# The bias of the output weights added to the residual by VectorE, at the end of a step, in place of GpSimd

## The edit

The function `residual` moves from GpSimd's program to VectorE's. There it is called in every step after the sums of the softmax (and, in steps 1 to 14, after the mean and variance of the group before). In the last step it stands right after the sums, before the additions of the output product of group 14. The operation, its shape and its data stay the same. GpSimd keeps the layer norm's small operations.

```diff
             pool.iota(type_iota[:, :], pattern=[[1, NT]], base=0, channel_multiplier=0,
                       allow_small_or_imprecise_dtypes=True).then_inc(const_ready, 1)
 
-            pool.wait_ge(wo_b_loaded, 16)
             pool.wait_ge(const_ready, 6)
-
-            def residual(i, o):
-
-                s = o % 2
-                pool.wait_ge(res_loaded[s], 16 * (i + o // 2 + 1))
-                pool.tensor_tensor(x_res[:, s, :, :], x_res[:, s, :, :],
-                                   wo_bias[:, :].unsqueeze(1).broadcast_to((P, T, D)),
-                                   ALU.add).then_inc(x_res_ready, 1)
...
-            residual(0, 0)
-            residual(0, 1)
             layer_norm(0, 0)
-            residual(0, 2)
             layer_norm(0, 1)
             with pool.Fori(0, (GROUPS - 4) // 2) as i:
-                for o in (2, 3):
-                    residual(i, o + 1)
-                    layer_norm(i, o)
-            residual(0, GROUPS - 1)
+                layer_norm(i, 2)
+                layer_norm(i, 3)
             layer_norm(0, GROUPS - 2)
             last_scales(GROUPS - 1)
...
+            def residual(i, o):
+
+                s = o % 2
+                if o == 0:
+                    dve.wait_ge(wo_b_loaded, 16)
+                dve.wait_ge(res_loaded[s], 16 * (i + o // 2 + 1))
+                dve.tensor_tensor(x_res[:, s, :, :], x_res[:, s, :, :],
+                                  wo_bias[:, :].unsqueeze(1).broadcast_to((P, T, D)),
+                                  ALU.add).then_inc(x_res_ready, 1)
...
                         for t in range(T):
                             tile_stats(i, o - 1, t)
                         mean_variance(i, o - 1)
+                    residual(i, o)
                 else:
 
                     softmax_sums(i, o)
+                    residual(i, o)
                     for t in range(T - 1):
                         add_residual(i, o - 1, t)
                         if t == 0:
```

## The computation

```python
adj = dep_type_matrix != 0
dep_emb = dep_emb_table[dep_type_matrix]
hi_t = (x @ W1h)[:, :, None] + dep_emb @ W1d + W1_b
hj_t = (x @ W2h)[:, None] + dep_emb @ W2d + W2_b
A = softmax(where(adj, sum(hi_t * hj_t, -1), -1e9), axis=2)
h_syn = relu((A @ x) @ gcn_w + gcn_b)
out = layernorm(x + h_syn @ Wo_w + Wo_b)
```

## Where the time went without the edit

| | before |
|---|---|
| median of 3 runs | 399.72 us (399.42 to 400.02) |
| the profiled execution's own time | 397.69 us |
| span of the profiled execution | 395.4 us |
| PE busy | 380.1 us (96%) |
| DVE busy | 298.1 us (75%) |
| ACT busy | 142.0 us (36%) |
| POOL busy | 81.7 us (21%) |
| POOL, x_res <- x_res, wo_bias | 16 times, 56.5 us in all, mean 3536 ns |
| chain that ended last, PE / DVE | 84% / 6% |
| granted PE clock, mean | 0.983 |

### One profiled run, no edit

One profiled execution on the slowest core, in us unless ns is written; L12 is line 12 of the kernel. 1 busy time (PEld: TensorE's weight loads), 2 busy tenths in 40 slices (PEclk: granted clock), 3 DMA queues, 4 the chain that ended last, 5 costly groups with the idle time before them and its releaser, 6 DMA issues.

```text
span 395.4 us, 10154 instructions
## 1 busy us (share of the span) xinstructions
PE 380.1 (96%) x3961; PEld 344.4 (87%) x3961; DVE 298.1 (75%) x671; ACT 142.0 (36%) x260; POOL 81.7 (21%) x81
## 2 busy tenths in 40 slices
PE   8996799999999999999999999999999999999993
PEld 7685589898989999898989999898989999898993
DVE  0687879778696959779595968869595968868495
ACT  2355133424334243423425243423424242433324
POOL 0003400402204040402204050401304050310404
PEclk9899699999999999999999999999999999999998
DMA  6999204442726072352717063262607154222204
GB/s 176 213 208 279 38 20 66 127 115 81 161 74 164 0 165 74 104 134 80 159 44 177 18 151 88 85 154 80 159 15 175 48 136 103 81 81 82 80 3 159
DMA packets 60979, 43.07 MB, mean 109 GB/s; under 512 B 42911, under 2 KB 60833, under 8 KB 60961
## 3 DMA queue, kind: packets, MB, share of 16 engines
q1 hardware_dynamic: 60960, 42.82, 44.9%
HBM read 30.23 MB, written 12.58 MB: 108 GB/s over the span
## 4 chain that ended last, share of the span: by engine, by line
PE 84%; DVE 6%; SPq 5%; DMA 2%; issue 1%; POOL 1%; ACT 0%; POOLq 0%; DVEq 0%
PE turn L989 48%; PE wide L989 24%; PE ps_score L1052 6%; PE wide L1096 5%; SPq L281 2%; DVE xT_lo L662 2%; DMA adj_sb<-in_adj 2%; DVE stats L738 1%; DVE y L729 1%; SPq L278 1%; SPq L263 1%; PE ps_score L1096 0%; SPq L275 0%; SPq L268 0%; DVE probT L676 0%
## 5 line engine op out<-in xcount | busy, mean ns | idle before, releaser
L812 DVE TENSOR_TENSOR xw<-turn,xw_bias 128x385 f32<-128x385 f32 x64 | 35.6, 558 | 57.3 <-PE turn L989 57.3
L375 POOL TENSOR_TENSOR rstd<-var_eps,minus_half 128x4 f32<-128x4 f32 x15 | 15.3, 1021 | 270.5 <-DVE var_eps L749 270.5
L989 PE MATMUL turn<-wo_hi,h_hi 128*128 128x384 f32 x192 | 67.6, 352 | 0.1
L989 PE MATMUL turn<-gw_hi,xT_hi 128*128 128x386 f32 x192 | 65.2, 340 | 0.0
L989 PE MATMUL turn<-gw_lo,xT_hi 128*128 128x386 f32 x192 | 65.2, 340 | 0.0
L989 PE MATMUL turn<-gw_hi,xT_lo 128*128 128x386 f32 x192 | 65.1, 339 | 0.0
L989 PE MATMUL turn<-wo_hi,h_lo 128*128 128x384 f32 x192 | 64.4, 335 | 0.0
L989 PE MATMUL turn<-wo_lo,h_hi 128*128 128x384 f32 x192 | 64.4, 335 | 0.0
L365 POOL TENSOR_TENSOR x_res<-x_res,wo_bias 128x1536 f32<-128x1536 f32 x16 | 56.5, 3536 | 35.4 <-DMA x_res<-in_x 34.9
L989 PE MATMUL wide<-xT_hi,g_hi 128*128 128x512 f32 x144 | 58.4, 405 | 4.3 <-DVE xT_lo L662 4.2
L483 ACT ACTIVATE yT<-wide,u_col 128x512 f32<-128x512 f32 x48 | 32.8, 688 | 78.7 <-PE wide L989 78.7
(11 more groups left out here) (97 smaller groups left out, 561.7 us busy)
## 6 DMA issues: line engine op xcount, KB each, us to landing
x_res<-in_x SPq DMA_DIRECT2D x16, 768.0 KB, 4.6
x_in<-in_x SPq DMA_DIRECT2D x60, 192.0 KB, 4.3
out<-y SPq DMA_DIRECT2D x14, 768.0 KB, 5.7
adj_sb<-in_adj SPq DMA_DIRECT2D x4, 512.0 KB, 8.7
out<-y SPq DMA_DIRECT2D x8, 192.0 KB, 1.9
w_d<-in_L_gnn_W_w SPq DMA_DIRECT2D x6, 192.0 KB, 2.9
y<-in_x SPq DMA_DIRECT2D x4, 192.0 KB, 8.2
gcn_raw<-in_L_gnn_gcn_w SPq DMA_DIRECT2D x1, 576.0 KB, 7.4
```

What stands on the lines that cost most here:

```text
L375: pool.tensor_tensor(rstd[:, s, :], var_eps[:, :], minus_half[:, :], ALU.pow).then_inc(ln_step, 1)
L812: dve.tensor_tensor(xw[:, t, 0:D + 1], turn[t][:, 0:D + 1], xw_bias[:, :], ALU.add).then_inc(xw_ready, 1)
L989: mm = pe.matmul(dst, lhs, rhs, start=(k == 0 and n == 0), stop=(k == K - 1 and n == 2))
```

## Expected

TensorE was taken to bound the kernel in the steady steps (84% of the chain of waits). The terms -7.4 + 1.0 + 1.75 gave about -4.7 us, or 395.0 us, with a range of 393.4 to 397.2 us.

## Timing with the edit

Run time went down by 1.3%.

The kernel after takes 393.63 us (median of 4 runs, 392.86 to 395.13), the kernel before, run beside it, 399.57 us (median of 4, 397.31 to 400.02). The ratio is 0.9867, with a 95% interval of 0.982 to 0.9914; it is taken between the means (393.81 and 399.12 us), so that by the means 5.3 us are gained and by the medians 5.9. The forecast was 395.0 us.

A forecast was written before the change was run, and what follows sets the result against it.

The forecast's parts named there:

- all three terms of the sum: Step 0 gains 7.4 us, the end of step 0 costs 1.0 us, the last step costs 1.75 us.
- The step on that gain: Step 0: without the GpSimd additions the aggregation starts near 43.2, not 50.61; 7.4 us gained, about 3 from the clock.
- The step on blocking: Step 0: GpSimd's first two additions hold VectorE up; two xT_lo subtractions took 7.81 us, a pair alone 1.29.
- transfers as the rival: Step 0: loads landing then cause the slow stretch, so it stays; 402.5 us; chance of slower 0.04.
- The cost in the second step: End of step 0: 1.75 us more on VectorE before step 1's probabilities; some 0.7 absorbed, 1.0 us stays.
- The cost in the last step: Last step: the addition stands before h_lo, for which TensorE already waits 0.4 us; the full 1.75 us is added.
- The steady steps: Steps 2 to 14: the addition of about 1.75 us fits VectorE's slack of over 3 us and costs nothing.

## Afterwards

### Why the prediction was right

The forecast was 395.0 us, 4.7 less than before, with a range of 393.4 to 397.2. The kernel took 393.63 us, near the lower end of the range. The medians differ by 5.9 us and the means by 5.3, and the interval of the ratio, 0.982 to 0.9914, reaches from 3.4 to 7.2 us less. The mechanism and all three terms of the sum held, each within 0.3 us.

**The main cause** is that two of GpSimd's sixteen additions ran beside VectorE in the first step and blocked it. There two subtractions of VectorE, 1.28 us when alone, took 7.81 us; TensorE waited 4.2 us for them, and ran a part of its matmuls at half clock. With the additions moved, the stretch from the scores to the aggregation of that step fell from 16.42 to 9.14 us. With those two alone put back on GpSimd the stretch was 15.22 us and the kernel took 399.0 us, as before. With all sixteen on GpSimd and those two only run later it took 392.0 us. So the gain comes from taking two operations out of that moment, and the engine that does them does not matter for it.

**The step on that gain** (without the two additions that stretch shrinks by 7.4 us, about 3 of them from the clock) held: 7.28 us. The waits of TensorE before, 3.00 and 1.24 us, make 4.24 of it. Of the other 3.0 us about 2.5 are the time in which matmuls came every 0.43 us and not every 0.23, with the granted clock at 0.50 of full speed, the 1.2 GHz level, from about 41 to nearly 48 us, after TensorE had stood nearly idle from 37 to 40. The last 0.5 us went where the row of matmuls was broken off and begun again at the two waits.

**The step on blocking** was put as VectorE being held up by GpSimd, against transfers as the rival. The DMA engines were as busy at that time after the change (share 1.19 against 1.24) with no stretched operation, so the transfers fall. That it is turns taken by whole operations, and not a shared rate, shows in two runs: with the two additions whole, single operations of VectorE waited for GpSimd's to end (3.46 and 3.67 us for operations of 0.68 and 0.42, each done within 0.6 us of the end of GpSimd's); with the same work cut into eight, GpSimd's total rose to 9.64 us but the pair of subtractions fell to 2.89. The Trainium skill, page "SBUF — State Buffer", section "Who interferes with whom", states this as a rule: a VectorE instruction with two SBUF inputs contends with a GpSimd one that reads SBUF, the one that comes second blocks fully, and a VectorE instruction with at most one SBUF input, outside its two-port modes, does not contend. The traces here agree: the blocked operations above all had two SBUF inputs, a subtraction that began 0.09 us ahead of one of the eight short GpSimd operations kept its 0.68 us while that one took 1.46 in place of 0.99, and operations of VectorE with one of their inputs in PSUM (0.41 us) or with a single input (0.42 us) kept their time beside GpSimd.

**The cost in the second step** (VectorE's first addition of 1.75 us delays the probabilities of that step; 0.7 us is absorbed and 1.0 stays) held: TensorE waits 0.80 us for the probabilities, and the stretch from the first aggregation to the last step is 0.87 us longer. With the first two additions back on GpSimd those 0.87 us were gone (326.50 us, as before the change, against 327.37).

**The cost in the last step** (the addition stands before h_lo, for which TensorE waits, so the full 1.75 us is lost) held but for a little: 1.53 us. With that addition alone put back on GpSimd the stretch at the end was 15.21 us again, as before the change, and the kernel took 391.2 us.

**The steady steps** cost nothing, as forecast: from 66 to 370 us TensorE is busy 304.0 of 304.0 us in both traces, although VectorE is busy 254.0 us there and not 235.3. Those 326.50 us say it more sharply, with 14 additions on VectorE and no time lost. The addition took 1.73 to 1.76 us (forecast 1.75). The other fourteen additions had done no harm on GpSimd either: they took 3.50 to 3.52 us each, in the steady step beside a transpose of VectorE (median 0.84 us before, 0.85 after) and xw additions that read PSUM (0.56 us in both), and of the 48 xT_lo subtractions only two in the first step took longer than the usual 0.68 us.

**What stays open** is the rest between the sum of the terms in the traces (-7.28 + 0.87 + 1.53 = -4.9 us) and the measured difference: 0.4 us by the means, 1.0 by the medians. Two things that vary from run to run are larger. One is the start: the scores of the first step began anywhere from 34.19 us (the profiled run of the kernel before) to 35.94 us in five profiled runs whose programs are the same up to there. The other is the time of the kernel before, which varied over 5 us (395.2 to 400.5), with mean granted clocks from 0.979 to 0.993, its shortest runs among those of the highest clock, and its shortest run was as fast as the slowest of the kernel after (395.1). A half-clock stretch that is longer in some runs than in others would explain that, but no trace of those runs shows it. That the total came within 1.4 us of the forecast is therefore in part luck; that the three terms came out is not.

### What to carry to other kernels

A side engine's operation costs by the moment at which it runs. In this kernel an elementwise operation on GpSimd that reads SBUF does harm where VectorE has critical operations with two SBUF inputs (0.68 us became 3.9), and none beside VectorE's transposes, reductions and reads of PSUM (0.84, 0.42 and 0.41 us, their usual times). Before such work is moved to VectorE, try it on the same engine at another time: here all sixteen additions left on GpSimd, with the first two released later, gave 392.0 us, against 393.6 us for the move (ratios to the kernel before of 0.9849 and 0.9867, whose intervals overlap, so the times do not tell them apart; the traces show that the first has neither of the move's two costs). If it is moved, the first and the last step have to be read for themselves, since the slack that hides 1.75 us in a steady step was too small in both (0.87 and 1.53 us lost).

### What the hardware showed that was not expected

- The blocking goes both ways. I had reckoned that GpSimd's short operations might stretch VectorE's addition; it was GpSimd that waited. Its first operation of the layer norm (128 x 4) took 1.02 us before and 2.36 us (median) after, when it starts beside VectorE's addition of 1.75 us. It also showed before: the second of GpSimd's two additions in the first step took 3.91 us, the first 3.44. ScalarE therefore waited 18.2 us for the scales in place of 5.6, which cost TensorE nothing in the steady steps.
- The length of GpSimd's operations matters more than their sum: eight of 0.99 to 1.46 us kept VectorE's pair at 2.89 us, two of 3.5 us stretched it to 7.81, with the same elements.
- In three traces a wait of TensorE in the first step was followed by a stretch at half clock, and beyond the waits themselves 3.0, 1.54 and 1.85 us were lost: in the kernel before (waits of 3.00 and 1.24 us), with the first two additions put back on GpSimd (2.81 and 1.73) and with them cut into tiles (2.04; 13.03 minus 9.14 minus 2.04 us is the 1.85). So a wait there can cost clearly more than its length. It need not: with the last addition back on GpSimd TensorE waited 2.54 us just before 32.10 us and the granted clock stayed at 1.00, while with the first two additions run later a wait of 2.58 us just before 32.62 us was followed by a granted clock of 0.58 from 32 to 36. The wait of 1.73 us was not followed by a lower clock either.
